# Reordering a software-pipelined attention loop and exchanging its PSUM copies between VectorE and ScalarE

### What does this kernel compute?

```
scores = einsum('bghtd,bgsd->bghts', qg, k_all) * SCALE
scores = where(allowed, scores, -inf)          # window of 128 keys
p = softmax(scores, axis=-1)
o = einsum('bghts,bgsd->bghtd', p, v_all)      # 4 groups, 2 heads each, 32 rows
x = x + einsum('bto,do->btd', o, Wo)
```

### What was edited?

ScalarE no longer copies the turned main weights (PT1). It takes over the copy of the turned tail weights (PT2) and that of the result (oT), one of them in every step behind the exponentials. VectorE copies PT1 at the end of each step; the reciprocal of unit n-1 now stands first in its step and the addition to x1 second, both ahead of the masking of unit n. TensorE turns the weights of unit n-2 directly behind the scores of unit n, then multiplies by values, then by the output weights, one step earlier than before. Operations, shapes, types and transfers stay as they are.

```diff
--- before.py
+++ after.py
@@ -596,19 +596,28 @@
                                          bias=nmax[:, u, g:g + 1], accum_out=esum[:, u, g:g + 1]
                                          ).then_inc(exp_done, 1)
 
-            def copy_pt1(u):
-                act.wait_ge(pt1_ps, u + 1)
-                if u >= 2:
-                    act.wait_ge(ot_ps, u - 1)
-                nc.scalar.copy(PT1[:, u % 2, :, :].rearrange("p g m -> p (g m)"), ps_PT1[:, :]).then_inc(pt1_done, 1)
-
-            for n in range(UNITS + 2):
+            def copy_pt2(q):
+                act.wait_ge(pt2_ps, q + 1)
+                if q >= 2:
+                    act.wait_ge(quad_ps, q - 1)
+                nc.scalar.copy(PT2[:, q % 2, :, :].rearrange("p g m -> p (g m)"), ps_PT2[:, :]).then_inc(pt2_done, 1)
+
+            def copy_ot(q):
+                act.wait_ge(quad_ps, q + 1)
+                if q >= 2:
+                    act.wait_ge(y_ps, q - 1)
+                nc.scalar.copy(oT[:, q % 2, :, :].rearrange("p h (i t) -> p i h t", i=QB),
+                               ps_oT.rearrange("p (i h t) -> p i h t", i=QB, h=H2)).then_inc(ot_done, 1)
+
+            for n in range(UNITS + 4):
                 if n < UNITS:
                     exps(n)
                 if n < 4:
                     place_keys(8 + n)
-                if n >= 2:
-                    copy_pt1(n - 2)
+                if n >= 3 and n % 2 == 1 and n < UNITS + 3:
+                    copy_pt2((n - 3) // 2)
+                if n >= 4 and n % 2 == 0:
+                    copy_ot((n - 4) // 2)
 
         @block.vector
         def _(dve):
@@ -849,19 +858,12 @@
                 dve.wait_ge(exp_done, G * (u + 1))
                 nc.vector.reciprocal(rsum[:, u, :], esum[:, u, :]).then_inc(rsum_done, 1)
 
-            def copy_pt2(q):
-                dve.wait_ge(pt2_ps, q + 1)
-                if q >= 2:
-                    dve.wait_ge(quad_ps, q - 1)
-                nc.vector.tensor_copy(PT2[:, q % 2, :, :].rearrange("p g m -> p (g m)"), ps_PT2[:, :]
-                                      ).then_inc(pt2_done, 1)
-
-            def copy_ot(q):
-                dve.wait_ge(quad_ps, q + 1)
-                if q >= 2:
-                    dve.wait_ge(y_ps, q - 1)
-                nc.vector.tensor_copy(oT[:, q % 2, :, :].rearrange("p h (i t) -> p i h t", i=QB),
-                                      ps_oT.rearrange("p (i h t) -> p i h t", i=QB, h=H2)).then_inc(ot_done, 1)
+            def copy_pt1(u):
+                dve.wait_ge(pt1_ps, u + 1)
+                if u >= 2:
+                    dve.wait_ge(ot_ps, u - 1)
+                nc.vector.tensor_copy(PT1[:, u % 2, :, :].rearrange("p g m -> p (g m)"), ps_PT1[:, :]
+                                      ).then_inc(pt1_done, 1)
 
             def finish_y(q):
                 dve.wait_ge(y_ps, q + 1)
@@ -869,17 +871,15 @@
                     dve.wait_ge(x1_done, NQ // 2)
                 nc.vector.tensor_tensor(x1[:, q, :], ps_y, x1[:, q, :], ALU.add).then_inc(y_done, 1)
 
-            for n in range(UNITS + 6):
+            for n in range(UNITS + 5):
+                if 1 <= n < UNITS + 1:
+                    invert(n - 1)
+                if n >= 6 and n % 2 == 0:
+                    finish_y((n - 6) // 2)
                 if n < UNITS:
                     masked(n)
-                if 1 <= n < UNITS + 1:
-                    invert(n - 1)
-                if n >= 3 and n % 2 == 1 and n < UNITS + 3:
-                    copy_pt2((n - 3) // 2)
-                if n >= 4 and n % 2 == 0 and n < UNITS + 4:
-                    copy_ot((n - 4) // 2)
-                if n >= 7 and n % 2 == 1:
-                    finish_y((n - 7) // 2)
+                if 2 <= n < UNITS + 2:
+                    copy_pt1(n - 2)
 
         @block.tensor
         def _(pe):
@@ -1055,7 +1055,7 @@
                     last = nc.tensor.matmul(ps_y, oT[:, q % 2, h, :], wo_sb[:, h, :], start=(h == 0), stop=(h == 1))
                 last.then_inc(y_ps, 1)
 
-            for n in range(UNITS + 5):
+            for n in range(UNITS + 4):
                 if n < UNITS:
                     scores(n)
                 if n < 4:
@@ -1065,16 +1065,16 @@
                     else:
                         pe.wait_ge(kt_act, len(KT_ACT) + n)
                     k_columns(8 + n)
+                if 2 <= n < UNITS + 2:
+                    p_columns(n - 2)
+                if n >= 3 and n % 2 == 1 and n < UNITS + 3:
+                    p_tail_columns((n - 3) // 2)
                 if 3 <= n < UNITS + 3:
                     values(n - 3)
-                    if n % 2 == 0:
-                        tail_part((n - 4) // 2)
-                if 2 <= n < UNITS + 2:
-                    p_columns(n - 2)
-                    if n % 2 == 1:
-                        p_tail_columns((n - 3) // 2)
-                if n >= 6 and n % 2 == 0:
-                    output((n - 6) // 2)
+                if n >= 4 and n % 2 == 0:
+                    tail_part((n - 4) // 2)
+                if n >= 5 and n % 2 == 1:
+                    output((n - 5) // 2)
 
 
 # ---- launch: one core; numpy only lays the inputs out ----
```

### What did one profiled run look like?

One profiled execution on the slowest core, in us unless ns is written; L12 is line 12 of the kernel. 1 busy time (PEld: TensorE's weight loads), 2 busy tenths in 40 slices (PEclk: granted clock), 3 DMA queues, 4 the chain that ended last, 5 costly groups with the idle time before them and its releaser, 6 DMA issues.

```text
span 127.9 us, 3248 instructions
## 1 busy us (share of the span) xinstructions
PE 85.7 (67%) x1226; PEld 69.4 (54%) x1226; DVE 76.1 (59%) x300; ACT 74.3 (58%) x229; POOL 42.8 (33%) x54
## 2 busy tenths in 40 slices
PE   0400099369999939920079758887979779794981
PEld 0300099247888829920079426565665657573750
DVE  0102999789999169951005662779486684946241
ACT  0199950432465995344013899889596967856300
POOL 0480300510008873630000036445373736446200
PEclk9999999999999999998555995999999999999999
DMA  2595596799995322399699999498010101011012
GB/s 36 162 361 153 127 220 154 215 266 365 411 431 240 119 77 87 82 256 231 213 230 194 174 209 308 115 298 245 18 46 3 41 5 41 5 41 47 1 44 84
DMA packets 16960, 20.32 MB, mean 159 GB/s; under 512 B 1701, under 2 KB 15943, under 8 KB 16350
## 3 DMA queue, kind: packets, MB, share of 16 engines
q1 hardware_dynamic: 14704, 10.27, 31.0%
q0 software_dynamic: 1328, 9.30, 22.8%
q10 hardware_dynamic: 912, 0.53, 1.5%
HBM read 16.97 MB, written 6.55 MB: 184 GB/s over the span
## 4 chain that ended last, share of the span: by engine, by line
PE 31%; DVE 20%; DMA 19%; ACT 16%; issue 8%; POOL 3%; ACTq 0%; DVEq 0%; POOLq 0%
ACT Pm L595 12%; DMA KVm<-tail_image,idx_rep 9%; DMA KT<-cond_w,cond_col 7%; PE bank L1055 6%; PE bank L901 5%; PE bank L1002 4%; PE bank L964 4%; PE bank L990 4%; PE bank L1039 3%; POOL tail_image L453 3%; PE bank L1026 3%; ACT newkv L603 3%; DVE Sm L843 3%; DMA tail_image<-newkv,idx_dest 2%; PE bank L961 2%
## 5 line engine op out<-in xcount | busy, mean ns | idle before, releaser
L595 ACT ACTIVATE Pm<-Sm,nmax 128x176 f32<-128x176 f32 x64 | 27.5, 431 | 8.0 <-DVE nmax L843 8.0
L469 POOL TENSOR_TENSOR Pm<-Pm,rsum 128x512 f32<-128x512 f32 x16 | 16.7, 1041 | 39.7 <-DVE rsum L850 39.7
L843 DVE CUSTOM_DVE_ANT_0 Sm<-bank,mask,q_scale_rows 128x176 f32<-128x176 f32 x64 | 21.9, 396 | 13.3 <-PE bank L990 12.7
L901 PE MATMUL bank<-wqkv_sb,x1T 128*128 128x256 f32 x64 | 16.5, 427 | 0.0
L901 PEld LDWEIGHTS bank<-wqkv_sb,x1T 128*128 128x128 f32 x64 | 13.9, 219 | 2.3
L964 PE MATMUL bank<-cst,KVm 128*128 128x128 f32 x32 | 7.0, 383 | 11.4 <-DMA KVm<-tail_image,idx_rep 9.6
L891 PE MATMUL bank<-wcd,x_sb 32*128 32x32 f32 x128 | 7.0, 396 | 11.3 <-DVE wcd L645 11.3
L453 POOL DMA_INDIRECT tail_image<-newkv,idx_dest x8 | 8.5, 1056 | 14.6 <-ACT newkv L540 12.4
L891 PEld LDWEIGHTS bank<-wcd,x_sb 32*128 32x128 f32 x128 | 6.9, 327 | 11.3 <-issue 11.3
L964 PEld LDWEIGHTS bank<-cst,KVm 128*128 128x128 f32 x32 | 5.5, 201 | 12.9 <-issue 10.5
L595 ACT ACTIVATION_READ_ACCUMULATOR Pm<-Sm,nmax 128x1 f32 x64 | 12.0, 187 | 0.0
(11 more groups left out here) (137 smaller groups left out, 166.8 us busy)
## 6 DMA issues: line engine op xcount, KB each, us to landing
main_values<-KVm SPq DMA_DIRECT2D x4, 512.0 KB, 7.3
V<-main_values SPq DMA_DIRECT2D x4, 512.0 KB, 5.6
tail_image<-KVt SPq DMA_DIRECT2D x1, 1536.0 KB, 7.6
x_sb<-x SPq DMA_DIRECT2D x2, 512.0 KB, 8.2
out<-x SPq DMA_DIRECT2D x8, 128.0 KB, 1.7
tail_values<-KVt SPq DMA_DIRECT2D x1, 768.0 KB, 6.3
V<-tail_values SPq DMA_DIRECT2D x4, 192.0 KB, 4.9
wqkv_sb<-w_qkv SPq DMA_DIRECT2D x2, 256.0 KB, 10.5
```

Source lines behind the costliest of these rows:

```text
L469: nc.gpsimd.tensor_tensor(Pm[:, u % 3, :, 0:WINDOW], Pm[:, u % 3, :, 0:WINDOW], inverse.to_broadcast([P, G, WINDOW]), ALU.mult).then_inc(n ...
L595: nc.scalar.activation(Pm[:, u % 3, g, :], Sm[:, u % 2, g, :], ACT.Exp, scale=-1.0, bias=nmax[:, u, g:g + 1], accum_out=esum[:, u, g:g + 1 ...
L843: nc.vector.tensor_tensor_reduce(Sm[:, u % 2, g, :], ps_S[g][:, 0:KEYS], mask[:, u, :], q_scale_rows[:, u, g:g + 1], 3e38, ALU.add, ALU.mi ...
L901: last = nc.tensor.matmul(to[:, j, :], x1T[:, 2 * k + j, f, :], wqkv_sb[:, f, columns], start=(f == 0), stop=(f == 1))
```

### How long did it take before?

| | us |
|---|---|
| median of three runs | 130.31 |
| the profiled execution, its own time | 129.72 |
| its span in the profile | 127.9 |
| TensorE busy | 85.7 |
| VectorE busy | 76.1 |
| ScalarE busy | 74.3 |
| GpSimd busy | 42.8 |
| first scores of the loop begin at | 71.41 |
| scores of the last unit begin at | 113.80 |

### What happened to the run time?

New time over old: 0.9564, so faster.

| | before | changed |
|---|---|---|
| median | 130.32 us (10 runs, 128.75 to 131.35) | 124.64 us (10 runs, 123.06 to 126.31) |
| profiled execution, its own time | 129.72 us | 125.34 us |
| its span | 127.9 us | 123.5 us |
| TensorE, VectorE, ScalarE, GpSimd busy | 85.7, 76.1, 74.3, 42.8 us | 88.6, 78.5, 72.8, 42.8 us |

The ratio is 0.9564, with a 95% interval of 0.9505 to 0.9623, so the kernel is about 5.7 us faster. The profiled execution of the changed kernel is one that the ratio leaves out as disturbed: it took 0.7 us more than the median, and its loop began 0.66 us later than that of before (first masking at 72.79 instead of 72.13 us). The two profiled executions therefore differ by only 4.38 us, and stretches of the loop are compared by their lengths.

The account below looks back on a forecast made before the run. The prediction took the steady pair to be bound by masking, exponentials, reciprocal and addition, 5.3 us. Gains of 2.5 (five pairs) and 2.0 (end), less 0.2 (beginning), made 4.3 us, hence 126.0 us, range 124.5 to 128.2.

Parts of the forecast that it names:

- its first half: Steady loop before: ring through ScalarE's main-weights copy, behind four exponentials, sets the 5.81 us pair; the change cuts it.
- a new wait of masking: VectorE, reciprocals ahead of masking: a unit's masking waits for all exponentials of the unit before, 2.45 us a step.
- TensorE's path: Steady loop, changed kernel: TensorE's own path, estimated at 5.1 us a pair, just fits inside the 5.3 us pair.
- The steady pair: Steady loop, changed kernel: two units take 5.3 us instead of 5.81.
- the ring of masking, exponentials, reciprocal and addition: Steady loop, changed kernel: 4.9 us for two steps plus about 0.4 for the addition, 5.3 us a pair.
- Five pairs: Steady loop: five pairs that took 5.81 us each together gain 2.5 us.
- The beginning: First steps, where ScalarE also places keys: masking's new wait costs about 0.2 us.
- The end: Last exponentials to last addition: 8.7 instead of 10.75 us, by sooner scaled weights and earlier output, gain 2.0.
- The sum: Whole kernel: 2.5 - 0.2 + 2.0 = 4.3 us gained.
- The way to the other side: Late VectorE main copy holds TensorE: step 3.0, pair 6.3, about 131.8 us; chance of slower by over 1% 0.04.

### Why was the prediction right, and where it missed?

The forecast was 126.0 us and faster; measured were 124.64 against 130.32 us. A steady pair of units is set by a ring, a closed path of work and waits that leads from one scores to the scores two units later. The main cause is the one that the forecast named in its first half: TensorE's ring no longer leads through a unit's exponentials on ScalarE. Before, TensorE waited 0.81 us a pair for ScalarE's copy of the turned main weights, which stood behind four exponentials, and the pair took 5.81 us. After, the same wait is 0.16 us for VectorE, the pair takes 5.26 us, and TensorE is busy for 97% of it instead of 86%.

What the forecast did not see is that none of the three parts of the change does this alone. Measured by itself, exchanging the copies brought the pair to 5.58 us, TensorE's new order to 6.01 (a loss), and putting the reciprocals first left it at 5.81. The whole change has 5.26. The parts hang together in this way: the turns can come early only if their bank is free early, which needs the copy behind VectorE's masking and not behind ScalarE's exponentials; and only if the scaled weights are there, which needs the reciprocal ahead of masking. With the turns early but the copy left on ScalarE, TensorE waited 0.90 us a pair for that copy. With copies and TensorE's order changed but the reciprocals moved back between masking and copy, TensorE waited 0.67 us for GpSimd and the pair took 5.83 us; with them behind the copy it took 6.43 us and the kernel 133.28 us. (Both of these kernels also had the addition to x1 last in VectorE's step, which alone left the pair at 5.26 us.) The early reciprocals, which the forecast counted in the steady pair only as a cost (a new wait of masking), are what keeps GpSimd's 1.04 us off TensorE's path. The two other combinations, early reciprocals with only the copies exchanged and with only TensorE's order, were not run. An estimate from the rings of 5.58 and 6.01 us is that neither would do better than these, since neither ring holds a reciprocal.

Point by point:

- **The steady pair, forecast 5.3 us, measured 5.26.** The size was right and the reason for it wrong. The forecast had the ring of masking, exponentials, reciprocal and addition set the pair, with TensorE's path, put at 5.1 us, fitting inside. The profile has it the other way round. TensorE's path is 0.72 us from scores to masking, 1.29 to VectorE's copy of the main weights, 0.83 to the turns and 2.42 to the next scores, 5.26 in all. The other ring is 2.29 us from masking to the reciprocal, 0.12 to the next masking, 2.28 to the next reciprocal, 0.10 to the addition and some 0.33 for the addition (the step from an addition to the masking straight behind it, in the kernel before), 5.12 in all. With the addition moved to the end of VectorE's step, and so out of this second ring, the pair stayed at 5.26 us and masking began to wait 0.40 us for scores. TensorE was busy for 5.10 us of the pair; what the forecast of its path left out is the wait of 0.16 us for VectorE's copy. The other ring was put 0.2 us too long. That the two errors met at 5.3 us is luck.
- **Five pairs, forecast a gain of 2.5 us, measured 2.76** (29.05 to 26.29).
- **The beginning, forecast a loss of 0.2 us, measured a gain of 0.20** (13.34 to 13.14). This was the missed term, and no row stood behind the 0.2. The masking's new wait is there and is larger than forecast: VectorE waits 0.91 us for the exponentials ahead of its second masking, and from the first masking to that of unit 2 pass 4.87 us instead of 4.09. From there to unit 5 pass 8.27 us instead of 9.25, which makes the loss good. The changed kernel did this at a lower mean clock of TensorE, 0.74 instead of 0.87, so the gain of the order itself may be larger; that is not shown.
- **The end, forecast a gain of 2.0 us, measured 2.00** between the last unit's first exponential and the end (10.75 to 8.75), by the reasons given, the earlier output and the sooner scaling. From the last unit's first masking to the end the gain is 2.07 us: TensorE's new order alone gave 1.14 of it, the exchanged copies on top 0.43 more, and reciprocals and addition first the remaining 0.50.
- **The sum, forecast 4.3 us, measured 5.03 in the two profiles** and about 5.7 in the medians. The loops of the profiles do not show the remaining 0.65. The kernel with only the addition moved, whose instructions are the same up to unit 5, had the clock at its upper level throughout that stretch and was 0.65 us shorter there than the changed kernel; that makes the clock a likely place for it, but it was argued from two profiles and not tested.
- **The way to the other side, 131.8 us,** in which the reciprocal's wait delays VectorE's main copy until a unit takes 3.0 us, did not happen: two units took 5.26 us. A loss of that size was near by another way, though: the same operations with reciprocals and addition behind the main copy took 133.28 us, since TensorE then waited 1.27 us a pair for GpSimd.

The Trainium skill, in Perfetto Trace Analysis, section Optimization Strategy, advises to find the gaps of the chosen engine, to identify the semaphore that each waits for, and to make that dependency start sooner or complete faster. The trace agrees for the first gap: the 0.81 us named ScalarE's copy, and moving it to VectorE closed that gap and took the pair from 5.81 to 5.58 us. The next gaps had to be closed together with it: with the turns made to start sooner and the copy left where it was, the pair became 0.20 us longer.

### What carries over to other kernels?

In a loop of engines that each run their steps in order, write down every ring, from an operation through its readers back to the same operation some units later, with the durations and hand-offs of the profile. A buffer that has to be free before it is written again is a link of the ring too. A reordering is to be judged with all its parts: here each part alone moved the pair by -0.23, +0.20 and 0.00 us, and together by -0.55. Look at where a cheap operation that feeds a slow engine stands in its step: the reciprocal of 0.18 us ahead of a scaling of 1.04 was worth 0.57 us a pair by its place once the copies and the turns had been moved, and nothing before that.

### What did the runs show of the hardware?

Copying the same 128x512 tile of fp32 out of PSUM took ScalarE 568 ns on average and VectorE 687, and the 128x256 tile 356 and 425 ns. With the copies exchanged alone VectorE was busy for 4.43 us a pair instead of 4.16 and ScalarE for 4.35 instead of 4.55. The 4.56 us of VectorE in the changed kernel are not due to the copies alone: with only the reciprocals and the addition put first, and no copy exchanged, it was busy for 4.49. The Trainium skill, in Perfetto Trace Analysis, section Optimizing Scalar/DVE Operations, puts the fixed overhead on PSUM at about 51 ns for ScalarE and 125 for VectorE. The sign agrees; the measured differences are 119 ns on the larger tile and 69 on the smaller.

The granted TensorE clock in the first stretch differed between executions of the same instructions. From the first masking to that of unit 5, where the changed kernel and the one with its addition last do the same, the tables by stage read (length; busy TensorE, its loads, VectorE, ScalarE, GpSimd; clock, DMA share, GB/s), the changed kernel first:

```profile
72.79:85.93 13.14, 11.85 (x179) 7.99 (x178) 9.38 (x48) 11.46 (x46) 6.02 (x8) 0.74 0.98 223
```

and then the one with its addition last:

```profile
70.86:83.35 12.49, 9.88 (x179) 6.71 (x178) 9.47 (x49) 11.59 (x47) 6.01 (x8) 1.00 0.98 209
```

At a mean clock of 0.74 TensorE was busy 11.85 us, at 1.00 only 9.88, and the stretch was 0.65 us shorter. In the changed kernel the clock fell between 74 and 76 us (mean 0.63), after TensorE had been busy for 1.90 of the 2.00 us before, and was at its lower level (0.50, that is 1.2 GHz) from 76 to 80 us; in the other kernel it stayed at 1.00 (2.4 GHz) from 70 us on. In the kernel before, the same stretch had a mean clock of 0.87. In the steady loop it was 1.00 in all three.
